# Order of ScalarE's work in the Sum stage and the front, w_down quantised in steps, and separate buffers at the FFN's end

## The edit

Sum stage: ScalarE makes the xn of tile j+1, then the transposed copy of tile j, then the f32 part of tile j. w_down's chunks 0 and 1 are quantised before the first tile, the others in four steps a tile over five tiles, and transposed six tiles after their first. Front: the sums for the next steps come in the middle of ScalarE's step, and of a step's four weight conversions two come at its end. The layer norm's first VectorE operations for the Sum stage move into the front's last step. FFN end: the last two tiles' layer norms use the free f_xT buffers and are transposed after layer-1 units 1 and 3; VectorE's part of units 0 and 1 moves into the FFN's last step; three layer-1 weights are loaded after the FFN's loads; four memsets (and four more between the attention's halves) move from VectorE to GpSimd.

```diff
     def p0_act(e):
...
-            cv_out_act(e, k)
+            if k < NP:
+                cv_out_act(e, k, 0, 2)
+            cv_sum_act(e, k + 1)
+            if k + 2 < NP:
+                ln_sum_act(e, k + 2)
             if k + 1 < NP:
                 ln_xn_act(e, k + 1)
...
-            cv_sum_act(e, k + 1)
-            if k + 2 < NP:
-                ln_sum_act(e, k + 2)
+            cv_out_act(e, k, 2 if k < NP else 0, 4)
...
     def a_act(e):
         e.wait_ge(ln_sc, 2)
+        a_xb_act(e, 0)
         for j in range(NT):
-            e.wait_ge(a_xin[j % 2], slot(j))
-            if j >= 2:
-                e.wait_ge(a_tr, j - 1)
-            e.activation(a_xb[j % 2], a_x[j % 2], AF.Identity, bias=ln_nb[:, j:j + 1],
-                         scale=ln_r[:, j:j + 1]).then_inc(a_xbd, 1)
+            a_xb_act(e, j + 1)
+            for c in d_at(j):
+                d_tr_act(e, c)
+            a_xT_act(e, j)
             if j >= 2:
                 e.wait_ge(a_st[j % 2], slot(j - 2))
             e.activation(a_so[j % 2], a_x[j % 2], AF.Identity, bias=ln_nb2[:, j:j + 1],
                          scale=ln_r2[:, j:j + 1]).then_inc(a_t, 1)
-            for c in d_at(j - 1):
-                d_tr_act(e, c)
-            if j >= 1:
-                a_xT_act(e, j - 1)
-        a_xT_act(e, NT - 1)
...
     def a_dve(e):
+        side_dve(e, 22)
+        side_dve(e, 23)
         for j in range(NT):
-            for c in d_at(j):
-                side_dve(e, 22 + c)
+            for c, a, b in d_steps(j):
+                side_dve(e, 22 + c, a, b)
...
-    D_AT = ((0, 0), (1, 0), (2, 0), (3, 5), (4, 10), (5, 15), (6, 20), (7, 25))
+    D_PER, D_LAG = 4, 6
+    D_FIRST = {c: 5 * (c - 2) for c in range(2, EC)}
     def d_at(j):
-        return [c for c, j0 in D_AT if j0 == j]
+        return [0, 1] if j == 0 else [c for c, j0 in D_FIRST.items() if j0 + D_LAG == j]
+    def d_steps(j):
+        return [(c, D_PER * (j - j0), min(D_PER * (j - j0 + 1), 18))
+                for c, j0 in D_FIRST.items() if 0 <= j - j0 < 5]
...
     def a_sp(e):
...
         for j in range(2, NT):
-            for c, j0 in D_AT[3:6]:
-                if j == j0 + 3:
-                    side_sp(e, 24 + c)
             a_load_sp(e, j)
+            for c, j0 in D_FIRST.items():
+                if c >= 4 and j == D_FIRST[c - 2] + 9:
+                    side_sp(e, 22 + c)
...
+    def n_buf(d):
+        return f_xT[d - (NT - 2)] if d >= NT - 2 else n_xb
...
     def f_sp(e):
...
-            if j == NT + 1:
-                for k in range(1, 4):
-                    l1w_sp(e, k)
...
     def n_sum_act(e, d):
...
-        if d >= 1:
+        if 1 <= d < NT - 2:
             e.wait_ge(n_st, 16 * d)
...
     def f_dve(e):
...
+                if j == NT + DLAG and si == 2:
+                    u_dve(e, 0, 0, False)
                 if si == 2:
                     n_var_dve(e, j - DLAG - 1)
+                if j == NT + DLAG and si == 2:
+                    u_dve(e, 0, 1, False)
...
-        for C, u in FIRST_UNITS:
+        for i, (C, u) in enumerate(FIRST_UNITS):
             u_pe(e, C, u)
+            if i in (1, 3):
+                ft_pe(e, ("n", NT - 2 + i // 2, 0))
...
         f_pool(e)
+        aug_pool(e)
```

More of the change, by code:

```diff
@@ L415, in side_sp, with side_dve @@
             e.dma_start(out=x, in_=src).then_inc(w4_in[k % 4], 16)
-    def side_dve(e, i):
+    def side_dve(e, i, a=0, b=18):
         chunks = SIDES[i]
@@ L425, in side_dve @@
             for h, job in enumerate(jobs):
+                if not a <= 2 * s + h < b:
+                    continue
                 if h < len(chunks):
@@ L675, in cv_fac_dve, with cv_out_act @@
         factor_dve(e, slice(18 + 2 * k, 20 + 2 * k), cv_fac)
-    def cv_out_act(e, k):
+    def cv_out_act(e, k, a, b):
         if k < 7:
             e.wait_ge(cv_fac, k + 2)
-        for n in cv_of(k):
+        for n in cv_of(k)[a:b]:
             if n < 8:
@@ L695, in cv_out_act, with cv_pool @@
                          AF.Sign if (n - 16) // 8 == 3 else AF.Copy).then_inc(cv_w, 1)
-    def cv_pool(e, k):
-        for n in cv_of(k):
+    def cv_pool(e, k, a, b):
+        for n in cv_of(k)[a:b]:
             if n < 16:
@@ L859, in p0_dve @@
             j = 2 * k - 2
+            if k == NP:
+                sm_first_dve(e)
             if k + 1 < NP:
@@ L981, in p0_pool @@
                                 in_=xqT_sb[t % 2]).then_inc(xq_st[t % 2], 16)
-            cv_pool(e, k)
+            cv_pool(e, k, 0, 2)
             if k in SIDE_AT:
                 side_pool(e, SIDE_AT[k])
+            cv_pool(e, k, 2, 4)
     def sm_ev_act(e, bl):
@@ L1000, in sm_act, with sm_first_dve @@
         e.activation(sm_sc, sm_sc, AF.Exp).then_inc(sm_exp, 1)
-    def sm_dve(e):
+    def sm_first_dve(e):
         e.wait_ge(q_o, QX[NP - 1] + 2)
@@ L1007, in sm_dve @@
             e.tensor_scalar(a, b, RS2, None, ALU.mult).then_inc(ln_sc, 1)
+    def sm_dve(e):
         e.wait_ge(sm_ev, 8)
@@ L1071, in a_sp @@
         side_sp(e, 23)
-        for c, j in D_AT[0:3]:
-            side_sp(e, 24 + c)
+        side_sp(e, 24)
+        side_sp(e, 25)
         for j in range(2, NT):
-            for c, j0 in D_AT[3:6]:
-                if j == j0 + 3:
-                    side_sp(e, 24 + c)
             a_load_sp(e, j)
+            for c, j0 in D_FIRST.items():
+                if c >= 4 and j == D_FIRST[c - 2] + 9:
+                    side_sp(e, 22 + c)
             if j in (4, 8):
@@ L1124, in a_xT_act, with a_xb_act @@
         e.activation(a_xT[j % 2], pb_at[j % 2], AF.Copy).then_inc(a_xTd, 1)
+    def a_xb_act(e, j):
+        if j >= NT:
+            return
+        e.wait_ge(a_xin[j % 2], slot(j))
+        if j >= 2:
+            e.wait_ge(a_tr, j - 1)
+        e.activation(a_xb[j % 2], a_x[j % 2], AF.Identity, bias=ln_nb[:, j:j + 1],
+                     scale=ln_r[:, j:j + 1]).then_inc(a_xbd, 1)
     def a_act(e):
         e.wait_ge(ln_sc, 2)
+        a_xb_act(e, 0)
         for j in range(NT):
-            e.wait_ge(a_xin[j % 2], slot(j))
-            if j >= 2:
-                e.wait_ge(a_tr, j - 1)
-            e.activation(a_xb[j % 2], a_x[j % 2], AF.Identity, bias=ln_nb[:, j:j + 1],
-                         scale=ln_r[:, j:j + 1]).then_inc(a_xbd, 1)
+            a_xb_act(e, j + 1)
+            for c in d_at(j):
+                d_tr_act(e, c)
+            a_xT_act(e, j)
             if j >= 2:
@@ L1201, in ft_item @@
             return "h", j - 2, si
-        if si == 5 and 0 <= j - DLAG - 1 < NT:
+        if si == 5 and 0 <= j - DLAG - 1 < NT - 2:
             return "n", j - DLAG - 1, 0
@@ L1210, in build, with ft_pe @@
                 FTN[ft_item(j, si)] = len(FTN)
-    def ft_pe(e, j, si):
-        item = ft_item(j, si)
+    for d in (NT - 2, NT - 1):
+        FTN["n", d, 0] = len(FTN)
+    def ft_pe(e, item):
         if not item:
@@ L1223, in ft_pe @@
         if kind == "n":
-            mm = blocks_pe(e, pb_tr[n % 2], n_xb, EC)
+            mm = blocks_pe(e, pb_tr[n % 2], n_buf(d), EC)
         else:
@@ L1227, in ft_pe, with ft_act @@
         mm.then_inc(ft_ps, 1)
-    def ft_act(e, j, si):
-        item = ft_item(j, si)
+    def ft_act(e, item):
         if not item:
@@ L1235, in ft_act @@
         if kind == "n":
-            e.activation(n_xb, pb_tr[n % 2], AF.Copy).then_inc(ft_ev, 1)
+            e.activation(n_buf(d), pb_tr[n % 2], AF.Copy).then_inc(ft_ev, 1)
             return
@@ L1269, in f_pe @@
                     mm.then_inc(y_ps, 1)
-                ft_pe(e, j, si)
+                ft_pe(e, ft_item(j, si))
                 d, half = j - DLAG, si // 3
@@ L1301, in n_sum_act @@
         e.wait_ge(d_x1, 2 * d + 2)
-        if d >= 1:
+        if 1 <= d < NT - 2:
             e.wait_ge(n_st, 16 * d)
-        e.activation(n_xb, f_g, AF.Identity, accum_out=ln_s[:, d:d + 1]).then_inc(*acs.up())
+        e.activation(n_buf(d), f_g, AF.Identity, accum_out=ln_s[:, d:d + 1]).then_inc(*acs.up())
         e.wait_ge(*acs.at())
-        e.activation(n_xb, f_g, AF.Square, accum_out=ln_q[:, d:d + 1]).then_inc(n_sum, 1)
+        e.activation(n_buf(d), f_g, AF.Square, accum_out=ln_q[:, d:d + 1]).then_inc(n_sum, 1)
     def n_var_dve(e, d):
@@ L1339, in n_xn_act @@
         e.wait_ge(n_rs, d + 1)
-        e.activation(n_xb, f_g, AF.Identity, bias=ln_nb[:, d:d + 1],
+        e.activation(n_buf(d), f_g, AF.Identity, bias=ln_nb[:, d:d + 1],
                      scale=ln_r[:, d:d + 1]).then_inc(n_xn, 1)
@@ L1364, in f_act @@
                     f_down_act(e, j - DLAG, 0)
-                ft_act(e, j, si)
+                ft_act(e, ft_item(j, si))
+                if (j, si) == (NT + DLAG, 2):
+                    ft_act(e, ("n", NT - 2, 0))
+        ft_act(e, ("n", NT - 1, 0))
     def f_job(j, h):
@@ L1414, in f_pool @@
                 e.wait_ge(ft_ev, FTN["n", d, 0] + 1)
-                e.dma_start(out=xn1T_d[128 * d:128 * d + 128, :], in_=n_xb).then_inc(n_st, 16)
```

(24 more changed lines are left out.)

## What the kernel has to compute

```python
xn = _layernorm(x)
# layer 0: s: linear "magnitude-preserving" attention over the 64x64 of each head
q, k, v = mp_linear(xn, w_q), mp_linear(xn, w_k), mp_linear(xn, w_v)   # rows of w normalised
scores = einsum('bnsh,bnsk->bnhk', normalize(q), normalize(k) / sqrt(S))
s = (xn * 0.5 + mp_linear(einsum(softmax(scores), v), w_o) * 0.5) / sqrt(0.5)
# layer 0: g: FFN with blockwise FP4 quantise + dequantise of activations and weights
h = silu(fp4_linear(xn, w_gate)) * fp4_linear(xn, w_up)
x = x + s * silu(fp4_linear(h, w_down))
xn = _layernorm(x)
# layer 1: causal attention, 16 heads of 64, and x @ sign(weight).T
x = x + attn(xn) * silu(xn @ sign(W).T)
```

## Baseline

| what | us |
|---|---|
| median of three runs (lowest, highest) | 3749.44 (3749.0, 3751.2) |
| the profiled execution's own time | 3750.31 |
| its span, slowest core (all: 3727.0 to 3748.8) | 3748.8 |
| busy: TensorE matmuls, VectorE, ScalarE | 2817.5, 2164.2, 1887.8 |
| matmuls of the Sum stage (L1114): busy; idle before them, ended by ScalarE L1124 | 197.4; 205.3 |
| x loads of 512 KB (64 of them), issue to landing, median | 4.0 |
| x loads of 1024 KB (front), issue to landing, median | 5.2 |
| two stores of the Sum stage's sums in the chain, at 939 and at 1021 us | 13.34, 14.97 |
| Sum stage in the chain: matmuls of two tiles that follow each other, start | 1077.45 (for 6.30), 1108.29 |
| a VectorE step on half a w_down chunk (L359, L367, L375, L379) | 1.6 |
| last matmul of the FFN ends; layer-1 projections run without a break from | about 2477.6; 2501.67 |

### One profiled run, no edit

How to read it: one execution, slowest core, us unless ns; L and a number is a source line. 1 busy time by engine, 2 the same in 40 slices (tenths; PEclk the granted TensorE clock), 3 DMA queues, 4 the chain that set the end, 5 groups by cost and what they waited for, 6 DMA issues and landing times.

```text
span 3748.8 us, 47372 instructions; the slowest of 8 cores (3727.0 to 3748.8 us)
## 1 busy us (share of the span) xinstructions
PE 2817.5 (75%) x14270; PEld 1338.7 (36%) x14270; DVE 2164.2 (58%) x3220; ACT 1887.8 (50%) x2549; POOL 277.1 (7%) x480
## 2 busy tenths in 40 slices
PE   3266555457344447999999999969989999788886
PEld 2133323223111113444444444434434444333332
DVE  6699979863222223777777777843433344354434
ACT  5477666654122221344444444431047777688885
POOL 0000000100000000000000000012211111000000
PEclk9977777777666668999999999979999999899999
DMA  6332444332422222022222222264333332388764
GB/s 197 114 122 97 146 151 135 129 126 92 168 98 85 70 71 111 27 69 69 69 70 69 69 70 69 74 206 114 94 88 94 79 79 76 81 208 208 177 157 148
DMA packets 255676, 410.17 MB, mean 109 GB/s; under 512 B 158012, under 2 KB 160060, under 8 KB 254022
## 3 DMA queue, kind: packets, MB, share of 16 engines
q1 hardware_dynamic: 210630, 253.49, 23.9%
q0 software_dynamic: 42688, 145.26, 10.8%
q10 hardware_dynamic: 2112, 8.39, 0.7%
HBM read 261.71 MB, written 145.23 MB: 109 GB/s over the span
## 4 chain that ended last, share of the span: by engine, by line
PE 55%; issue 16%; ACT 12%; DVE 9%; DMA 6%; POOL 0%; ACTq 0%; DVEq 0%; SPq 0%; POOLq 0%
PE ps_u L1259 7%; PE ps_o L1266 7%; PE ps_s L1281 6%; PE ps_s L1627 6%; PE ps_s L1114 5%; PE ps_u L1459 5%; PE ps_u L1471 5%; PE ps_o L1641 5%; ACT mem L1652 3%; DMA s_tm<-mem 3%; DVE mem L379 2%; PE ps_u L1736 2%; PE ps_u L921 2%; PE ps_s L474 2%; ACT mem L504 1%
## 5 line engine op out<-in xcount | busy, mean ns | idle before, releaser
L1652 ACT ACTIVATE mem<-ps_s 128x1024 bf16<-128x1024 f32 (+2 forms) x640 | 548.6, 894 | 199.9 <-PE ps_s L1627 192.4
L1627 PE MATMUL ps_s<-mem 65*128 65x512 bf16 (+3 forms) x1280 | 351.3, 356 | 79.9 <-ACT mem L1652 73.7
L474 PE MATMUL ps_s<-identb_sb,mem 128*128 128x128 bf16 x2016 | 184.2, 249 | 289.2 <-ACT mem L504 114.4
L1641 PE MATMUL ps_o<-mem 128*128 128x512 bf16 (+3 forms) x1280 | 350.9, 356 | 27.4 <-DVE mem L1659 26.2
L1114 PE MATMUL ps_s<-mem 128*128 128x512 bf16 x512 | 197.4, 570 | 205.3 <-ACT mem L1124 205.3
L1281 PE MATMUL ps_s<-mem 128*128 128x512 bf16 x1408 | 341.2, 385 | 0.0
L1259 PE MATMUL ps_u<-mem 128*128 128x512 bf16 (+1 forms) x1536 | 337.8, 363 | 4.4 <-DMA mem<-xqT 4.4
L1266 PE MATMUL ps_o<-mem 128*128 128x512 bf16 (+1 forms) x1536 | 336.4, 362 | 0.0
L1354 ACT ACTIVATE mem<-ps_u 128x512 f32<-128x512 f32 x192 | 107.8, 562 | 380.4 <-PE ps_u L1259 238.7
L474 PEld LDWEIGHTS ps_s<-identb_sb,mem 128*128 128x128 bf16 x2016 | 153.0, 112 | 341.5 <-issue 321.3
L1150 DVE TENSOR_TENSOR mem<-mem,ps_s 128x1024 f32<-128x1024 f32 x32 | 39.1, 1222 | 403.1 <-PE ps_s L1114 403.1
(11 more groups left out here) (183 smaller groups left out, 4092.4 us busy)
## 6 DMA issues: line engine op xcount, KB each, us to landing
mem<-x_in SPq DMA_DIRECT2D x64, 512.0 KB, 4.0
mem<-x_in SPq DMA_DIRECT2D x16, 1024.0 KB, 5.2
s_tm<-mem POOLq DMA_DIRECT2D x32, 512.0 KB, 2.9
mem<-s_tm SPq DMA_DIRECT2D x32, 512.0 KB, 5.4
x<-mem POOLq DMA_DIRECT2D x32, 512.0 KB, 7.1
g<-mem POOLq DMA_DIRECT2D x32, 512.0 KB, 3.0
mem<-x SPq DMA_DIRECT2D x32, 512.0 KB, 6.1
out<-mem POOLq DMA_DIRECT2D x32, 512.0 KB, 5.3
```

What stands on the lines that cost most here:

```text
L474: mm = e.transpose(ps[:, 128 * b:128 * b + 128], x[:, 128 * b:128 * b + 128], identb)
L1627: mm = e.matmul(ps_s[t % 2][:, off:off + w], kt[z][:, 128 * jb:128 * jb + 128], qt[z][:, q0:q0 + w], start=True, stop=True)
L1641: mm = e.matmul(ps_o[m4 % 2][:, q0 - 512 * q4:q0 - 512 * q4 + w], vt[z][:, 128 * jb:128 * jb + 128], PT[t % 3][:, off:off + w], start=(jb ...
L1652: e.activation(PT[t % 3][:, 0:tot], ps_s[t % 2][:, 0:tot], AF.Exp, scale=0.125).then_inc(h_E, 1)
```

## On the chip

| | before | after |
|---|---|---|
| median of four runs, us (lowest, highest) | 3750.04 (3749.0, 3751.2) | 3474.73 (3471.61, 3487.05) |
| the profiled execution's own time | 3750.31 | 3487.05 |
| its spans over the eight cores | 3727.0 to 3748.8 | 3441.0 to 3485.5 |

The account below looks back on a forecast made before the run. The change was taken to act mostly on the Sum stage, bound by a ring through ScalarE's wait for a store. Gains of 175 (Sum stage) + 35 (front) + 18 (FFN end) + 3 (elsewhere) = 231 give 3520 us, range 3455 to 3590.

Parts of the forecast that it names:

- The store of a tile's sums: Sum stage: ScalarE's f32 part waits for the store of two tiles back, xT copy behind it; 13.5 us a tile, 432 us.
- five pauses, 87 us: Sum stage: five times VectorE quantises a w_down chunk ahead of an add; TensorE idles 24.5 us instead of 7.
- a ring of x load, xn, copy and f32 part: Sum stage after the change: x load released by the f32 part, then ScalarE's work and handovers, about 8.0 us.
- A gain of 175 us in the Sum stage: Sum stage: 525 us falls to 350, from 256 us of ring, some 30 of transposes and 50 to 65 of loads.
- w_gate, w_up and w_down loads that hold back x loads: Sum stage after the change: these loads holding back x loads add 50 to 65 us.
- w_down's transposes: Sum stage after the change: these add some 30 us to the 256 us.
- The front: at most 3 us a step, 35 us in all: Front: VectorE is busy 35.4 of a 41 us step, so moving sums and store waits gives little; last steps included.
- the hazard of early sums: Front: early sums wait for an unissued x load, 5.2 us in 16 steps; part of the slower case, chance 0.03.
- The FFN's end: 18 us: FFN end: TensorE waits for last layer norms and a slowed s_tm load; 18 of 24 us idle gained, memsets delaying GpSimd's stores.
- Elsewhere 3 us: Rest of the kernel outside Sum stage, front and FFN end: a gain of 3 us.
- the total of 231 us: Whole kernel: gains of 175 + 35 + 18 + 3 = 231 us, giving about 3520 us.

## Looking back

### Why the prediction was right, and where its sizes were off

The main cause of the 275 us is the Sum stage, 244 us shorter on core 4 (550.6 to 306.7 us, from the end of the product of attention with w_v and w_o, which stands before it, to the FFN's first matmul; 240 us by the medians of the eight cores). Two parts of the change made that, and each was undone alone: with ScalarE's old order back, in which TensorE's copy stands behind a wait for a store, the kernel took 143 us more; with w_down's old schedule back, whole chunks ahead of one tile's add, 82 us more. In the stage itself the two took 152 and 88 us more by those medians, which is all of it. The forecast was 3520 us in a range of 3455 to 3590; the kernel took 3474.7.

- *The store of a tile's sums, which ScalarE's f32 part waits for, sets the Sum stage at 13.5 us a tile, and xn and the transposed copy ahead of it take the store off the ring.* Right. ScalarE's waits for these stores fell from 325.6 to 3.4 us over the stage. With the old order alone put back, and w_down still in steps, they were 317.9 us and a tile took 14.0 us again.
- *VectorE's whole w_down chunks cost five pauses, 87 us.* Right: with the whole chunks back, under the new order, the kernel took 82 us more, and the adds on both sides of a chunk were 30.5 us apart.
- *What remains is a ring of x load, xn, copy and f32 part, 8.0 us a tile.* Right in kind: a turn took 7.6 us, from one f32 part to the next, in the mean of the 22 turns that hold neither a chunk's transposes, nor a w_gate or w_up load, nor the one store wait that was left. A third buffer for x, which moved the same bytes with one more tile of lead, took another 84 us off the kernel. The Trainium skill, DMA: Bandwidth & Descriptors, in its rules for kernel authors, advises issuing a DMA early and waiting for it late, so that its fixed cost overlaps; this run agrees.
- *A gain of 175 us in the Sum stage.* This is the term of the sum that was mis-sized: it measured 244. Counted as the forecast did, from the stage's first matmul to the FFN's first, the stage went from 529.0 to 295.2 us, where 525 and 350 were taken. Most of the 55 us between 295 and 350 are loads: 64 us were left for w_gate, w_up and w_down loads that hold back x loads, but the two turns with a w_gate or w_up load took 20.8 and 19.5 us, and the one with a store wait, beside a w_down load, 11.4, which is 29 us beyond the ordinary in sum. The ring of 7.6 instead of 8.0 us gave 13 us, and w_down's transposes 7: the six turns with them took 10.0 to 12.4 us, 23 us beyond the ordinary instead of 30. And 10 us ahead of the first matmul were not counted: it comes 11.6 us behind the product instead of 21.5, with two chunks to transpose there instead of three.
- *The front: at most 3 us a step, 35 us in all.* The sum came out at 27, but by luck, since two errors nearly cancel. Steps 6 to 14 gained 4.3 us each and the last two 15.0 in sum. VectorE, 35 us busy, could fill a step of 36.5 us: ScalarE's waits for stores, from 640 us to the front's end, fell from 22.6 to 5.6 us. The forecast had read 5.6 us of VectorE's idle time a step and took 3 of them without a reason. Steps 1 to 6 lost 4.4 us each. The forecast named an x load as the hazard of early sums; the one that struck was the load of w_v and w_o rows. SyncE issues it only behind a load that waits for VectorE, so it was still 4 us short of landing when ScalarE came for it in one such step, and these waits made 57 us in all. With those sums alone back at the step's end the kernel took 3432.7 us, 48 us less.
- *The FFN's end: 18 us.* It measured 7.6 on core 4, and 4.6 by the medians of the eight cores (108.3 to 103.7). The forecast saw GpSimd's memsets delay its stores and still took too much: the projections began 26 us sooner against the stages ahead of them, and gave 19 of them back, 14.0 in one pause behind the memsets. With these memsets back on VectorE the pause was 7.6 us and the stretch 99.1 us by the medians; in the kernel's time that could not be told apart.
- *Elsewhere 3 us.* The memsets between the attention's halves were overlooked as a term: TensorE waited 11.31 us behind them on VectorE and waits 2.35 us now, and attention took 10.6 us less on core 4, 10.4 by the medians of the eight cores (947.6 to 937.2). No run put them back alone. Cores 0 and 1 of the profiled execution, with the same short wait, took 2.6 and 5.7 us more, at a granted clock of 0.92 and 0.90 in attention's second half instead of 0.96.

So the mechanism was right, and the total of 231 us is short mainly by the 69 us of the Sum term. On core 4 the Sum stage, the front, the FFN's end and all else came to 243.9, 27.3, 7.6 and 7.6 us, 286.4 in all; the kernel's time goes by the slowest core, another one after the change, and fell by 275.

### What to carry to other kernels

Where two engines pass tiles through a pair of buffers, write the ring down: everything between one release of a buffer and the next, transfers included. Work that waits for a slow release should stand behind what the next engine needs, and the ring left over gives the new time; one more buffer tells whether it is really that ring. When work is moved ahead to fill an engine's idle time, look up when each of its inputs was issued, in the order of the queue that issues it: here sums moved ahead within a step met their own loads, and cost more than half of what the rest of that part gained.

### What the runs showed of the hardware

- TensorE's granted clock in the Sum stage is a mean between its two levels of 1.2 and 2.4 GHz. It was 0.62 over 525 us before, in which TensorE was busy 224 us; 0.73 over 461 us (busy 210) with the old order alone put back; 0.81 over 300 us (busy 181) after; and 0.86 over 227 us (busy 158) with the third buffer. The stage's 512 matmuls took 197.4 us busy before and 147.2 after. The Trainium skill, TensorE: Matmul & The Clock Gate, part 1 on the clock gate, says that the default is the throttled state and that activity releases it; these rows agree.
- A memset of 2048 bf16 elements took 1.76 us on VectorE and 1.80 us on GpSimd, on 128 partitions and on one alike. The Trainium skill, VectorE: DVE Perf Modes, section on zero memsets, has a memset take one cycle per element whatever the type; the trace agrees on the type, for VectorE's memsets of 128 elements took 0.165 us in f32 and in bf16. Moving the memsets cost nothing in length, only in what stood behind them on either engine.
- The Sum stage's own x loads of 512 KB landed in 3.6 us before the change, 3.9 after and 4.5 with the third buffer (medians, core 4), while the stage's traffic rose from 100 to 185 and 244 GB/s. The 4.0 and 4.2 us of the two profile pages are medians over the FFN's loads of the same size too.
